# Two layers of attention and experts in one kernel: expert choice routed in two halves of the batches

### What does this kernel compute?

```python
x = x + 0.5 * L0_ffn(layernorm(x))    # stage 0: experts choose tokens
x = x + L0_attn(layernorm(x))         # stage 1: attention in patches of 40 tokens
x = x + 0.5 * L0_ffn(layernorm(x))    # stage 2: experts choose tokens, the same weights
x = x + 0.5 * L1_ffn(layernorm(x))    # stage 3: tokens choose experts
x = x + L1_attn(layernorm(x))         # stage 4: causal attention
x = x + 0.5 * L1_ffn(layernorm(x))    # stage 5
```

```python
probs = softmax(x @ gate_w)                  # 8 experts
g, m = top_k(transpose(probs), k=64)         # each expert takes 64 of the 256 tokens of a batch
h = gelu(x[m] @ w1) @ w2                     # 128 -> 512 -> 128, per expert
out[m] += g * h
```

### What was edited?

Stages 0 and 2 are routed in two halves: half 0 is batches 0 to 3 (tiles 0 to 7, groups 0 and 1, pairs 0 and 1), half 1 the rest. The parts of `Front.vector` and of the choice become methods that take a half h: `statistics`, `normalise_group`, `largest_logits`, `probabilities`, `probabilities_turned`, `best_eight` (rounds), `positions`, `gates_and_positions` on VectorE, `copy_group` and `exponentials` on ScalarE, `turn_group`, `router_logits`, `turn_probabilities`, `turn_choice` on TensorE. The choice of a half has 32 rows, still of 256 columns.

- Stage 0: half 0 stands ahead of the experts, as the whole did.
- Stage 2: half 0 is done by the attention stage ahead (`attention.follow`). In step 6 VectorE takes both groups' statistics and normalises them between the four maxima, TensorE transposes them among scores and values, ScalarE copies; after shifted_queries(7) TensorE computes the logits. In step 7 come softmax, the turned probabilities, rounds 0 to 2, finish(7, 0), rounds 3 and 4, finish(7, 1), rounds 5 and 6, add(7), round 7 and the positions.
- Both stages: half 1 lies in the experts of pairs 0 and 1. Pair 0: statistics in steps 0 and 1, normalising in 1 and 2, transposes in 2 and 4, logits in 5, exp in 6, turned probabilities in 7, a round in 8 and one in 9. Pair 1: two rounds in each of steps 0, 1 and 2, positions in 3, TensorE turns the choice in 4, VectorE copies it in 5 and prepares pair 2's tiles in 5 to 8 instead of 2 to 5.
- The broadcast of positions is made for two experts at a time into one bank (2 x 256 columns) and spread by one VectorE instruction of 512 columns. The row selectors are those of two pairs only and are used in place; the copy of line 391 is gone.
- GpSimd: the roots of groups 0 and 1, `choice_constants` (fill 32 x 2048), the roots of groups 2 and 3, then the constants of attention.

```diff
+    def best_eight(self, dve, h, rounds):
+        net, v, chain = self.net, self.net.nc.vector, self.chains[h]
+        for r in rounds:
+            src = net.leftT if r else net.probT
+            chain.then_wait(v.max(net.best[:, :], src[:, :]))
+            chain.then_wait(v.match_replace(net.leftT[:, :], net.best[:, :], src[:, :], TAKEN))
...
         def spread(i, e):
 
-            dve.wait_ge(self.bcast.sem, self.bcast.at(i, e + 1))
-            dve.wait_ge(self.combined.sem, self.combined.at(i, max(e - 3, 0)))
-            v.tensor_scalar(net.back[:, e % 4, :], net.bank[6 + e % 2][:, 0:S], net.number_col[:, :], None,
-                            ALU.is_equal).then_inc(self.spread.sem, 1)
+            dve.wait_ge(self.bcast.sem, self.bcast.at(i, e // 2 + 1))
+            dve.wait_ge(self.combined.sem, self.combined.at(i, max(e - 2, 0)))
+            both = slice(e % 4, e % 4 + 2)
+            v.tensor_scalar(net.back[:, both, :], net.bank[6].rearrange("p (a k) -> p a k", a=2),
+                            net.number_col[:, :], None, ALU.is_equal).then_inc(self.spread.sem, 1)
...
+        def second_half_probabilities(e):
+
+            if e == 0:
+                self.statistics(dve, 1, 0)
+            if e == 1:
+                self.statistics(dve, 1, 1)
+                self.normalise_group(dve, 1, 0)
+            if e == 2:
+                self.normalise_group(dve, 1, 1)
+            if e == 5:
+                self.largest_logits(dve, 1)
+            if e == 6:
+                self.probabilities(dve, 1)
+            if e == 7:
+                self.probabilities_turned(dve, 1)
+            if e >= 8:
+                self.best_eight(dve, 1, ROUNDS_0[e - 8])
+
+        def second_half_choice(e):
+
+            if e < 3:
+                self.best_eight(dve, 1, ROUNDS_1[e])
+            if e == POSITIONS_AT:
+                self.positions(dve, 1)
+            if e == PREPARE_LATE:
+                self.gates_and_positions(dve, 1)
+
         def experts(i, more):
             for e in range(E + 2):
-                if e == E and more:
-                    select(i + 1)
-                if e < E:
+                if e < E and e % 2 == 0:
                     spread(i, e)
                 if e >= 2:
                     add(i, e - 2)
-                if more and 2 <= e < 6:
-                    prepare_tile(i + 1, e - 2)
+                if i == 0:
+                    second_half_probabilities(e)
+                if i == 1:
+                    second_half_choice(e)
+                tile = e - (PREPARE_LATE if i == 1 else 2)
+                if more and 0 <= tile < 4:
+                    prepare_tile(i + 1, tile)
...
         def experts(i, more):
             for e in range(E + 2):
+                if e < E and e % 2 == 0:
+                    broadcast(i, e)
                 if e < E:
-                    broadcast(i, e)
                     up(i, e)
                 if 1 <= e <= E:
                     down(i, e - 1)
                 if e >= 2:
                     combine(i, e - 2)
+                if i == 0 and e in (2, 4):
+                    self.turn_group(pe, 1, e // 2 - 1)
+                if i == 0 and e == 5:
+                    self.router_logits(pe, 1)
+                if i == 0 and e == 7:
+                    self.turn_probabilities(pe, 1)
+                if i == 1 and e == POSITIONS_AT + 1:
+                    self.turn_choice(pe, 1)
                 if e == E and more:
                     gather(i + 1)
```

322 lines of the change are left out of this document (233 added, 89 removed).

### What did one profiled run look like?

How to read it: one execution, slowest core, us unless ns; L and a number is a source line. 1 busy time by engine, 2 the same in 40 slices (tenths; PEclk the granted TensorE clock), 3 DMA queues, 4 the chain that set the end, 5 groups by cost and what they waited for, 6 DMA issues and landing times.

```text
span 1108.5 us, 21844 instructions
## 1 busy us (share of the span) xinstructions
PE 885.3 (80%) x7931; PEld 695.2 (63%) x7931; DVE 716.9 (65%) x2247; ACT 454.3 (41%) x800; POOL 224.9 (20%) x256
## 2 busy tenths in 40 slices
PE   3499946776754999589999975687888767999996
PEld 3388834444442888578888862344444436988885
DVE  6677656878756677985444446788888648444444
ACT  1133314566730334442445431355445633254552
POOL 7300001000010000400666411000000010166641
PEclk9999965999965999878999995799999967899999
DMA  8800000000000000010111120000000000011113
GB/s 228 249 1 1 1 1 1 2 1 2 2 1 0 1 1 1 10 30 3 48 45 44 31 81 1 1 2 1 2 1 2 1 20 19 11 48 43 46 27 115
DMA packets 27734, 31.26 MB, mean 28 GB/s; under 512 B 5999, under 2 KB 20214, under 8 KB 27632
## 3 DMA queue, kind: packets, MB, share of 16 engines
q1 hardware_dynamic: 22640, 20.55, 6.2%
q0 software_dynamic: 4992, 9.32, 3.2%
HBM read 22.51 MB, written 8.26 MB: 28 GB/s over the span
## 4 chain that ended last, share of the span: by engine, by line
PE 58%; DVE 29%; ACT 8%; issue 4%; POOL 0%; DMA 0%; DVEq 0%
PE bank L1095 9%; PE banks0to L541 6%; PE banks0to L1057 5%; DVE score_max L1307 4%; PE banks0to L1058 4%; PE banks0to L1059 4%; PE banks0to L549 4%; PE bank L1081 4%; PE bank L560 3%; PE bank L1550 3%; ACT stacks_and_choice L1466 2%; PE banks0to L1530 2%; ACT hidden L1461 2%; PE bank L274 2%; PE banks0to L1535 2%
## 5 line engine op out<-in xcount | busy, mean ns | idle before, releaser
L790 DVE TENSOR_TENSOR hidden<-silu_gate,banks0to 128x512 f32<-128x512 f32 x110 | 75.7, 688 | 151.0 <-PE banks0to L1059 149.6
L1479 ACT ACTIVATE normed_T<-banks0to 128x1024 f32<-128x1024 f32 x80 | 82.6, 1032 | 102.5 <-PE banks0to L1535 102.3
L994 ACT COPY hidden<-bank 128x512 f32<-128x512 f32 x110 | 64.6, 587 | 141.6 <-PE bank L1081 141.6
L1095 PE MATMUL bank<-l_w,hidden 128*128 (+1 forms) x880 | 118.2, 278 | 2.7 <-ACT hidden L994 2.7
L1095 PEld LDWEIGHTS bank<-l_w,hidden 128*128 128x128 f32 x880 | 110.7, 194 | 13.4 <-ACT hidden L994 3.7
L1307 DVE TENSOR_REDUCE score_max<-banks0to 128x8 f32<-128x1024 f32 x80 | 97.7, 1221 | 18.9 <-PE banks0to L1535 16.7
L957 POOL DMA_INDIRECT stacks_and_choice<-l_ffn_normed,v_tokens x78 | 75.6, 970 | 121.1 <-DVE v_tokens L944 97.2
L969 POOL DMA_INDIRECT l_ffn_results<-normed_T,v_tokens x78 | 78.4, 1005 | 74.1 <-DVE normed_T L811 44.0
L187 POOL TENSOR_TENSOR ln_rstd<-ln_var_eps,minus_half 128x4 f32<-128x4 f32 x24 | 24.6, 1025 | 305.0 <-DVE ln_var_eps L180 305.0
L988 ACT ACTIVATE silu_gate<-banks0to 128x512 f32<-128x512 f32 x110 | 65.9, 599 | 41.0 <-PE banks0to L1059 38.9
L418 DVE SCALAR_TENSOR_TENSOR expert_sum<-bank,gate,expert_sum 128x128 f32<-128x128 f32 x224 | 62.7, 342 | 28.0 <-PE bank L560 28.0
(11 more groups left out here) (253 smaller groups left out, 1832.8 us busy)
## 6 DMA issues: line engine op xcount, KB each, us to landing
l_w<-in_L_ffn_w_e SPq DMA_DIRECT2D x2, 2048.0 KB, 13.4
stacks_and_choice<-l_ffn_results SPq DMA_DIRECT2D x8, 512.0 KB, 5.4
l_w<-in_L_ffn_w SPq DMA_DIRECT2D x1, 2048.0 KB, 10.7
l_ffn_normed<-stacks_and_choice SPq DMA_DIRECT2D x8, 256.0 KB, 2.3
stacks_and_choice<-l_ffn_normed,v_tokens POOLq DMA_INDIRECT x78, 2.5
l_ffn_results<-normed_T,v_tokens POOLq DMA_INDIRECT x78, 2.3
x_tokens<-in_L_attn_x SPq DMA_DIRECT2D x4, 256.0 KB, 3.8
out_x<-x_tokens SPq DMA_DIRECT2D x4, 256.0 KB, 2.3
```

The lines of the kernel that those rows point to most:

```text
L790: v.tensor_tensor(net.hidden[:, i % 2, :], net.sil[:, i % 2, :], net.bank[2 + i % 2], ALU.mult).then_inc(self.gated.sem, 1)
L1095: ins = mm(net.bank[5 + i % 2][:, 0:D], net.hiddenT[:, i % 2, f, :], w2, start=(f == 0), stop=(f == FT - 1))
L1479: nc.scalar.activation(net.pT[:, i % 2, :, :], net.scores[:, 1], ACT.Exp).then_inc(self.exps.sem, 1)
```

### How long did it take before?

| | us |
|---|---|
| median of 3 runs | 1111.6 |
| lowest and highest | 1109.65, 1113.08 |
| the profiled execution | 1110.25 |
| its span, first to last instruction | 1108.5 |
| busy: TensorE, VectorE, ScalarE, GpSimd | 885.3, 716.9, 454.3, 224.9 |

### What did the forecast say?

TensorE bounds steady pairs; waits for VectorE's dependent routing bound stage 2's front. Terms −9.95 − 19.6 + 18.6 + 1.0 = −9.95 us against the profiled 1110.25 gave a forecast of 1101 us, range 1093 to 1108.

### Faster or slower?

The kernel now needs 0.77% less time.

| | before | after |
|---|---|---|
| median, us | 1111.6 | 1102.1 |
| lowest, highest | 1109.1, 1113.1 | 1098.1, 1104.6 |
| the profiled execution | 1110.25 | 1103.42 |
| its span | 1108.5 | 1101.6 |

The ratio is 0.9923, with a 95% interval of 0.9907 to 0.9939: 9.5 us by the medians.

A forecast was written before the change was run, and what follows sets the result against it.

The forecast's parts named there:

- stage 0's first up product: Stage 0's front, routing only half the tiles ahead of the experts: first expert 9.95 us earlier, near 38 instead of 47.96.
- last add to stage 2's first up, with the add: Stage 2's front: only one round, positions, turn and preparation remain after attention's last add, about 12.0 us instead of 38.3.
- attention steps 6 and 7: End of stage 1: added routing work makes shifted_queries 4.4 us later and step 7 2.2 us longer.
- pair 0, stage 2: First expert pair of stage 2: half 1's transposes, logits, turned probabilities and a gelu wait add 4.1 us.
- pair 1, each stage: Second expert pair of stages 0 and 2: TensorE's turn and its waits for VectorE add 5.2 us a stage.
- pair 0, stage 0, with the fills: First expert pair of stage 0: 4.1 us of added routing work plus 1.0 for the q_stack and k_stack fills.
- Rival B: Attention absorbs less, delays at upper bounds (9.9 for 6.6), and logits take 3.42 in both pairs 0: 1107 us, chance 0.10.
- Rival A: Pair 1's rounds fit VectorE's 6.4 spare us, only TensorE's own work adds: 4.3 us a stage, 1091 us, chance 0.12.
- D: VectorE becomes the bound of pairs 0 and 1, its added 16.9 us a stage all exposed: 1116 us, chance 0.06.
- The fills: GpSimd's q_stack and k_stack fills in stage 0's pair 0 delay a normalisation 2 us, 1.0 left after VectorE's spare time.
- Rival C: Each ScalarE table switch in pairs 0 is followed by an equal gap, 5.2 us in all: 1106 us, chance 0.06.
- Signs of being wrong: Pairs 0 and 1 growing beyond 14 us, a clock of 0.5 in them, or key_scores(7, 0) over 9 us late.

The follow-up runs named there:

- the filler: Changed kernel plus 6 and 9 unused TensorE transposes ahead of the third and fourth query scores of attention 7: 1100.3 us, ratio 0.9903 to the kernel before.

### Why was the prediction right, and where its terms were off?

The forecast was 1101 us, the median is 1102.1, within the range. By its steps, from the traces:

| step | predicted, us | measured, us |
|---|---|---|
| stage 0's first up product | -9.95 | -10.6 |
| last add to stage 2's first up, with the add | 12.4 for 38.7 | 12.4 |
| attention steps 6 and 7 | +6.6 (bounds 2.0 and 9.9) | +10.1 (+7.7 in one of five traces) |
| pair 0, stage 2 | +4.1 | +3.0 |
| pair 1, each stage | +5.2 | +4.7 |
| pair 0, stage 0, with the fills | +5.1 | +6.2 (+4.0 in five of nine traces) |

**The fronts.** Right by mechanism and size. Both the normalisation with half a fill and the copy without one came out nearly as worked: the eight tiles took 3.76 us and were done at 10.1 for "near 10.6", the copy took 0.20.

**Attention.** The mechanism was right, the size was off by 3.5 us, and just above the upper bound. shifted_queries(7) came 5.7 us later for 4.4, the first scores another 2.8 for 0.8, and the rest of step 7 took 1.6 more for 1.4. The step that failed is "I take 0.8 since the earlier trace rows has the clock at 1.00 until 307.4": it took the clock of before for a stretch into which the change itself puts waits. With them the clock fell, shifted_queries, transposes and logits went at the lower level, and the logits took 3.53 us, 1.4 more than the 2.1 assumed. With the filler 5.9 us are left, close to the 6.6 of the sum, and with the logits at 1.90 us by chance 7.7. Rival B named this clock and its price, 3.3 us, and had it as a minor case; in the attention it is what happened. Its other half, slow logits in pairs 0, did not: 1.95 us there.

**Step 7.** The prediction added up small delays of scores beside the rounds. In truth the rounds themselves, begun at 324.13, carry the end: the last add keeps its 9.1 to 9.4 us behind the turned probabilities wherever the logits stand. The sum hid this: the idle 12.4 us of the earlier trace rows lie partly ahead of the logits (5.12 us of waiting), where no round can use them.

**Pairs 0 and 1.** The sum for two stages was 18.6 and 1.0 for the fills; the traces give 18.6 in all. Stage 2's pair 0 was taken 1.1 too long: a group of transposes moves what follows by 0.5 and not 0.66, the logits take 1.95 for 2.1, the wait for gelu is 0.24 for 0.4; that is 0.6, and the rest I can't place. Pair 1 came out 0.5 under. Rival A, pairs that hide more, is refuted: added VectorE time in pair 1 is exposed to four fifths. So is D in its price: VectorE's additions in pair 1, 25.8 busy us of 29.54, press but do not set everything.

**The fills.** Predicted 1.0 with bounds 0 and 5.3; the runs show 0.6 to 1.0 where the normalisation began behind q_stack's fill, 2.6 where it began within it, and 3.6 where the clock fell as well. The forecast had it begin within q_stack's fill, at 47, and took off 1.0 for VectorE's spare time; whether it does begin there turns on less than 1 us. In the trace shown the normalisation begun at 46.26 ended at 49.6, past q_stack's end (46.5) and k_stack's (48.2). The Trainium skill, SBUF — State Buffer, Who interferes with whom, lets the one that issues first hold the port for its instruction; the rows show waiting through two fills, more than that sentence alone would give, as line 345 did before.

**Rival C.** No drain shows behind the two table loads of pair 0 (ScalarE in order of time):

```profile
366.26 1.28 ACT L561 ACT_TABLE_LOAD   x1
367.55 0.26 ACT L561 ACTIVATE router_prob<-router_logit 128x64 f32<-128x64 f32 x1
367.83 1.28 ACT L582 ACT_TABLE_LOAD   x1
369.12 0.60 ACT L582 ACTIVATE hidden<-banks0to 128x512 f32<-128x512 f32 x1
```

Each activation begins 0.01 us after its load's end, and the first load 0.01 us after the copy ahead of it (365.98, 0.27 long). The Trainium skill, ScalarE: Activation LUTs, What ACT_TABLE_LOAD costs, adds a drain of about 1380 ns to every switch. It is in this trace neither ahead of a load nor behind it, and the measurement decides.

**Signs of being wrong.** The nearest to come true was key_scores(7, 0) "more than 9 us late": behind the add of batch 4 it is 8.5 us later (37.3 for 28.8). Pairs 0 and 1 grew by 10.9 and 7.7 us, under the 14 named.

**What balanced.** By these rows the sum is -8.2 us where the forecast's was -9.95: 3.5 more in the attention and 1.1 in stage 0's pair 0, against 2.1 less in the other pairs and 0.7 in the fronts. The traces differ by 6.9; the other 1.3 lie where the kernels do the same, from stage 0's pair 3 to the add of batch 4 in attention and from stage 2's pair 3 to the end. Stage 0's pair 0 has 2.2 us more than in five of the nine traces; with theirs the sum is -10.4, and the medians' -9.5 lies between. So the forecast was near partly by luck: its errors had both signs.

### What carries over to other kernels?

Work split in two costs twice, and pays only where one half fills idle time of a stage that is bound elsewhere: here the half inside the attention was worth all of the 10 us, the other half nothing. When added work on one engine lengthens TensorE's waits, count TensorE's next microseconds at the lower clock: taking a wait away, or putting small work into it, is worth trying first. A long fill should be put beside a stretch where VectorE has room, not just somewhere else. And a shift of 2 us in one trace can be the clock: look at the same place in the traces of kernels that leave it alone.
